# Queries projected transposed in pairs of token tiles, one-hot tables in the main loop's end, words unpacked ahead of the gate

**Profiler page.** How to read it: one execution, slowest core, us unless ns; L and a number is a source line. 1 busy time by engine, 2 the same in 40 slices (tenths; PEclk the granted TensorE clock), 3 DMA queues, 4 the chain that set the end, 5 groups by cost and what they waited for, 6 DMA issues and landing times. The chain is left out here.

```text
span 985.5 us, 16793 instructions
## 1 busy us (share of the span) xinstructions
PE 921.6 (94%) x4878; PEld 714.4 (72%) x4878; DVE 836.5 (85%) x1194; ACT 605.1 (61%) x1197; POOL 337.6 (34%) x299
## 2 busy tenths in 40 slices
PE   6899789999999999999999999999999868889996
PEld 5787567777777777777777777777777646656664
DVE  5998588889888888988988898898988878788885
ACT  6766477767776777777677677677767523323222
POOL 1331113332322424224234234324233344345443
PEclk9999989999999999999999999999999989999999
DMA  8630245454453453454454443444544030400001
GB/s 286 225 125 25 86 149 172 136 173 141 145 169 134 145 173 129 150 169 128 150 169 129 151 167 131 170 146 135 173 141 161 12 97 1 115 0 1 1 1 44
DMA packets 99175, 122.04 MB, mean 124 GB/s; under 512 B 8407, under 2 KB 75007, under 8 KB 99005
## 3 DMA queue, kind: packets, MB, share of 16 engines
q1 hardware_dynamic: 99133, 121.53, 38.0%
HBM read 120.07 MB, written 1.44 MB: 123 GB/s over the span
## 5 line engine op out<-in xcount | busy, mean ns | idle before, releaser
L41 PE MATMUL bank<-x_hi,w_hi 128*128 128x512 f32 x580 | 231.1, 398 | 16.5 <-DVE x_lo L446 7.7
L643 DVE SCALAR_TENSOR_TENSOR m_v<-bank,conv_w,m_v 128x510 f32<-128x510 f32 (+2 forms) x240 | 178.9, 746 | 71.1 <-ACT m_v L907 51.7
L41 PE MATMUL bank<-x_lo,w_hi 128*128 128x512 f32 x580 | 228.5, 394 | 0.0
L41 PE MATMUL bank<-x_hi,w_lo 128*128 128x512 f32 x580 | 227.7, 393 | 0.0
L1065 POOL TENSOR_TENSOR m_o_lo<-m_raw_o,m_o_hi 128x512 fp32r<-128x512 f32 x64 | 81.9, 1280 | 418.1 <-DVE m_y_lo L1010 411.2
L41 PEld LDWEIGHTS bank<-x_hi,w_hi 128*128 128x128 f32 x580 | 110.3, 190 | 41.5 <-DVE x_lo L446 7.7
L863 ACT ACTIVATE m_ex<-csb,ncs_tok 128x256 f32<-128x256 f32 x256 | 127.9, 499 | 11.7 <-DVE m_sc L937 11.4
L41 PEld LDWEIGHTS bank<-x_hi,w_lo 128*128 128x128 f32 x580 | 110.2, 190 | 24.0
L41 PEld LDWEIGHTS bank<-x_lo,w_hi 128*128 128x128 f32 x580 | 110.5, 191 | 22.9
L937 DVE TENSOR_TENSOR m_sc<-m_ex,cb 128x1536 f32<-128x1536 f32 x64 | 112.5, 1758 | 3.9 <-ACT m_ex L865 3.9
L41 PE MATMUL bank<-m_o_hi,m_y_hi 128*128 128x512 f32 x256 | 107.2, 419 | 1.6 <-DVE m_y_lo L1010 1.4
(11 more groups left out here) (226 smaller groups left out, 1660.4 us busy)
## 6 DMA issues: line engine op xcount, KB each, us to landing
raw_main<-in_w_main SPq DMA_DIRECT2D x66, 512.0 KB, 5.9
csb<-cs_rows SPq DMA_DIRECT2D x64, 512.0 KB, 3.8
csb<-cs_rows SPq DMA_DIRECT2D x64, 256.0 KB, 5.2
m_raw_o<-in_w_out SPq DMA_DIRECT2D x64, 256.0 KB, 5.9
raw<-in_w_side SPq DMA_DIRECT2D x17, 256.0 KB, 4.6
xt<-in_ctx_t SPq DMA_DIRECT2D x8, 256.0 KB, 4.4
k_t<-in_q_dn SPq DMA_DIRECT2D x8, 256.0 KB
feat<-in_ctx_tok SPq DMA_DIRECT2D x2, 768.0 KB, 7.2
```

The lines of the kernel that those rows point to most:

```text
L41: ins = nc.tensor.matmul(out, w, x, start=first and n == 0, stop=last and n == len(pairs) - 1, skip_group_check=extra)
L643: return nc.vector.scalar_tensor_tensor(out=v3[:, :, k:], in0=p3[:, :, 0:SEQ - k], scalar=w, in1=v3[:, :, k:], op0=ALU.mult, op1=ALU.add)
```

**Starting point.**

| what | value |
|---|---|
| median of 3 runs | 987.56 us (987.25 to 989.18) |
| the profiled execution's own time | 987.31 us |
| its span | 985.5 us |
| PE, DVE busy in the span | 94%, 85% |
| ACT, POOL busy in the span | 61%, 34% |
| main loop's end and attention, 775 to 845 us: PE, DVE busy | 53.40, 57.69 us of 70 |
| feed-forward loop, 866 to 953 us: PE, DVE busy | 79.90, 75.35 us of 87 |

**Task.**

```python
# cross attention (text: 4 tiles of 128 tokens; features: 2 contexts of 512 rows)
features_n = rmsnorm(features, fn_w)
Q = rmsnorm(text @ Wq.T + bq, qn_w)
K = rmsnorm(features_n @ Wk.T + bk, kn_w)
attended = softmax(Q @ K.T / sqrt(512)) @ features_n
# feed-forward, 512 -> 2 * 1376 -> 512
w_gu = sc[g_idx] * (nibbles - (zeros + 1)[g_idx])   # 4 groups; w_down likewise with 10
h = silu(x @ w_gate) * (x @ w_up)
out = h @ w_down
```

**Change tried.** Queries are projected with the weights as the stationary operand, for two token tiles at a time, and come out transposed; ScalarE adds the bias and squares, TensorE sums the squares over the features. The root is no longer multiplied into the query: it is the scale of the exponential and of the negated maximum. The query's norm weight is multiplied into the key's weight row earlier in the kernel. The one-hot tables take three operations each in place of four, on VectorE, in the main loop's end; the low halves of the first context's keys move from there to the attention stage. The last sum of squares is taken by TensorE from three tiles, without GpSimd's last two additions. In the feed-forward loop unpacking words and expanding them are separate functions, in another order, and the down weights have a words tile of their own.

```diff
@@ main loop's end: TensorE, VectorE, GpSimd
+            def last_squares():
+                pe.wait_ge(S["sq_sum"], 8 * GROUPS - 2)
+                pe.wait_ge(S["y_sq"], 8 * GROUPS)
+                pe.wait_ge(S["y_g"], 8 * GROUPS)
+                for tt in range(TT):
+                    ts = slice(tt * P, tt * P + P)
+                    for n, part in enumerate((sqa[:], sq[:, 0, :], sq[:, 1, :])):
+                        ins = nc.tensor.matmul(bank_y[:, 2 * tt:2 * tt + 2], part[:, ts], t["ones2"][:], start=(n == 0),
+                                               stop=(n == 2))
+                ins.then_inc(S["ss_mm"], 1)
...
-            for kt in range(KT):
-                dve.wait_ge(S["k_hi"], kt + 1)
-                nc.vector.tensor_tensor(x_lo[:, kt, :], t["k_t"][:, kt, 0:CTX], x_hi[:, kt, :].bitcast(F32),
-                                        ALU.subtract)
+            dve.wait_ge(S["ld_idx"], 64)
+            for n in range(3):
+                one_hot(nc, dve, t["hot"], raw, gate_th, "gu", 4, n)
             take_sums(GROUPS - 1)
+            one_hot(nc, dve, t["hot"], raw, gate_th, "dn", 10, 0)
             dve.wait_ge(S["rstd"], GROUPS + 1)
...
+            one_hot(nc, dve, t["hot"], raw, gate_th, "dn", 10, 1)
             normalize_in(nc, dve, ln_s, out_acc, ln, 0)
+            one_hot(nc, dve, t["hot"], raw, gate_th, "dn", 10, 2)
...
-                if O:
+                if O and not (isinstance(g, int) and g == GROUPS and j >= 1):
                     add_squares(*lag(g, j, 3))
@@ one_hot
-        ins = nc.vector.tensor_scalar(at, idx, 0.0, float(groups), ALU.is_lt, ALU.mult)
+        ins = nc.vector.tensor_scalar(at, idx, float(-groups), float(groups - 1), ALU.max, ALU.min)
     elif n == 1:
-        ins = nc.vector.tensor_tensor(at, idx, at, ALU.add)
-    elif n == 2:
-        ins = nc.vector.tensor_scalar(at, at, 0.0, float(groups - 1), ALU.max, ALU.min)
+        ins = nc.vector.tensor_scalar(rows, at, group[:, 0:1], None, ALU.is_equal)
     else:
-        ins = nc.vector.tensor_scalar(hot, at, group, None, ALU.is_equal)
+        ins = nc.vector.scalar_tensor_tensor(out=rows, in0=at, scalar=group[:, 1:2], in1=rows,
+                                             op0=ALU.is_equal, op1=ALU.add)
@@ attention: TensorE
-            def project(t):
-                row_product(bank_row[:], src_hi[:, t % 2], src_lo[:, t % 2], (S["src_lo"], t + 1), wq_hi, wq_lo)\
-                    .then_inc(S["proj"], 1)
+            def project(b, d):
+                pe.wait_ge(S["src"], 2 * b + 2)
...
+                out, ds = bank_q[d][:, 0:SEQ], slice(d * P, d * P + P)
                 for kt in range(KT):
+                    nc.tensor.matmul(out, wq_hi[kt][:, ds], src_hi[:, kt, :], start=(kt == 0), stop=False)
+                    nc.tensor.matmul(out, wq_lo[kt][:, ds], src_hi[:, kt, :], start=False, stop=False)
+                pe.wait_ge(S["src_lo"], 2 * b + 2)
+                for kt in range(KT):
+                    ins = nc.tensor.matmul(out, wq_hi[kt][:, ds], src_lo[:, kt, :], start=False, stop=(kt == KT - 1))
+                ins.then_inc(S["proj"], 1)
+            def sum_queries(b):
+                pe.wait_ge(S["ssq"], KT * b + KT)
+                pe.wait_ge(S["q_lo"], KT * b + 1)
+                for t in range(2):
+                    for d in range(KT):
+                        ins = nc.tensor.matmul(bank_sums(b)[:, 2 * t:2 * t + 2], sq[:, d, t * P:t * P + P], ones2[:],
+                                               start=(d == 0), stop=(d == KT - 1))
+                ins.then_inc(S["ssm"], 1)
@@ attention: ScalarE, VectorE
+            def keep_query(b, d):
...
+                nc.scalar.activation(q_hi[:, d, :], bank_q[d][:, 0:SEQ], ACT.Identity, bias=bq[:, d:d + 1])\
+                    .then_inc(S["q_t"], 1)
+                nc.scalar.activation(sq[:, d, :], bank_q[d][:, 0:SEQ], ACT.Square, bias=bq[:, d:d + 1])\
+                    .then_inc(S["ssq"], 1)
...
-                nc.scalar.activation(ex[:, t % 2, :], bank_sco[:], ACT.Exp, bias=nmax[:, t:t + 1],
-                                     scale=float(HID) ** -0.5, accum_out=ssum[:, t:t + 1]).then_inc(S["ex"], 1)
+                nc.scalar.activation(ex[:, t % 2, :], bank_row(t)[:], ACT.Exp, bias=nmax[:, t:t + 1],
+                                     scale=rq[:, t:t + 1], accum_out=ssum[:, t:t + 1]).then_inc(S["ex"], 1)
...
-            def bias(t):
-                nc.vector.tensor_tensor(qb[:, t % 2, :], bank_row[:], rows[:, 1, :], ALU.add).then_inc(S["qb"], 1)
-            def scale(t):
-                nc.vector.scalar_tensor_tensor(out=qb[:, t % 2, :], in0=qb[:, t % 2, :], scalar=rq[:, t:t + 1],
-                                               in1=rows[:, 0, :], op0=ALU.mult, op1=ALU.mult).then_inc(S["qn"], 1)
+            def low_key(kt):
+                nc.vector.tensor_tensor(key_lo[0][kt], k_t[:, kt, 0:CTX], key_hi[0][kt].bitcast(F32), ALU.subtract)\
+                    .then_inc(S["kb_lo"], 1)
+            def low_query(b, d):
+                nc.vector.scalar_tensor_tensor(out=q_lo[:, d, :], in0=bank_q[d][:, 0:SEQ], scalar=bq[:, d:d + 1],
+                                               in1=q_hi[:, d, :].bitcast(F32), op0=ALU.add, op1=ALU.subtract)\
+                    .then_inc(S["q_lo"], 1)
+            def mean(b):
+                nc.vector.tensor_scalar(msq[:, 2 * b:2 * b + 2], bank_sums(b)[:, 0:4:2], HID * RMS_EPS, None, ALU.add)\
+                    .then_inc(S["msq"], 1)
@@ attention: TensorE's list after
+            for d in range(KT):
+                project(0, d)
             transpose_x(2)
+            transpose_x(3)
+            sum_queries(0)
             score(0)
+            score(1)
+            for d in range(KT - 1):
+                project(1, d)
             transpose_exponential(0)
+            project(1, KT - 1)
+            transpose_exponential(1)
+            attend(0)
+            sum_queries(1)
+            attend(1)
...
@@ feed-forward loop: VectorE
+                if f + 1 < NF:
+                    words(2 * f + 3)
+                if f < NF - 1:
+                    words_down(f)
                 dve.wait_ge(S["g_th"], f + 1)
                 nc.vector.scalar_tensor_tensor(out=gate[0:m, b, :], in0=gate_th[0:m, b, :], scalar=1.0,
...
                 if f + 1 < NF:
-                    unpack_part(2 * f + 3)
+                    expand_part(2 * f + 3)
+                if f < NF - 1:
+                    expand_down(f)
                 dve.wait_ge(S["u_mm"], f + 1)
...
-                if f < NF - 1:
-                    unpack_down(f)
                 if f + 2 < NF:
                     unpack_part(2 * f + 4)
```

More of the change, by code:

```diff
@@ L71, in mamba @@
         d_row = sb("d_row", [P, HEADS])
-        neg_a = sb("neg_a", [P, 1])
-        dt_bias = sb("dt_bias", [P, 1])
+        columns = sb("columns", [P, 2])
+        neg_a, dt_bias = columns[:, 0:1], columns[:, 1:2]
         ones_row = sb("ones_row", [P, SEQ])
@@ L99, in mamba @@
         f_lo = sb("f_lo", [P, 2, HID], F32R)
-        rows = sb("k_rows", [P, 2, HID])
+        rows = sb("k_rows", [P, 3, HID])
         neg_half8 = sb("neg_half8", [P, 8])
@@ L103, in mamba @@
         kb = sb("kb", [P, 2, HID])
-        scratch = sb("scratch", [P, HID], BF16)
+        scratch = hot["gu"][0]
         th = sb("th", [P, 2, TOK])
@@ L186, in _ @@
                 load_side(2)
-                for n, name in enumerate(("kn_w", "bk")):
+                for n, name in enumerate(("kn_w", "bk", "qn_w")):
                     sp.dma_start(rows[:, n, :], dram[name].partition_broadcast(P)).then_inc(ld_rows_k, 16)
@@ L560, in _ @@
                     if g == 2:
-                        dve.wait_ge(ld_rows_k, 48)
+                        dve.wait_ge(ld_rows_k, 64)
+                        nc.vector.tensor_tensor(rows[:, 0, :], rows[:, 0, :], rows[:, 2, :], ALU.mult).then_inc(dt_dve, 1)
+                        dve.wait_ge(dt_dve, 11)
                     if g >= 2:
@@ L626, in mamba @@
             conv_w=conv_w, conv_b=conv_b, norm_w=norm_w, d_col=d_col, dt_tok=dt_tok, ncs_tok=ncs_tok, cb=cb, banks=banks,
-            raw=raw_main, csb=csb, k_t=k_t, ld_w=ld_w, ld_rows=ld_rows, w_hi=w_hi, w_lo=w_lo, sqa=sqa, v=v, first=first))
+            raw=raw_main, csb=csb, k_t=k_t, hot=hot, ld_w=ld_w, ld_rows=ld_rows, w_hi=w_hi, w_lo=w_lo, sqa=sqa, v=v, first=first))
     keep.close()
@@ L677, in main_loop @@
     rstd, ln, ln_s = t["rstd"], t["ln"], t["ln_s"]
-    names = ("k_hi rows mask gate_th gate_s x_th x_silu tr x_tok ex sc y_mm y_a y_g y_hi y_lo "
+    names = ("k_hi ld_idx rows mask gate_th gate_s x_th x_silu tr x_tok ex sc y_mm y_a y_g y_hi y_lo "
              "y_sq sq_sum o_hi o_lo o_mm ss_mm ms rstd acc_out").split()
@@ L738, in _ @@
             load_w(GROUPS, 1)
+            for m in ("gu", "dn"):
+                sp.dma_start(t["hot"][m][1][:], dram[f"group_{m}"]).then_inc(S["ld_idx"], 16)
             for j in range(3):
                 load_o(*lag(GROUPS, j, 3))
```

(196 more changed lines are left out.)

136 lines of the change are left out of this document (45 added, 91 removed).

**Predicted.** VectorE's serial list was taken to set the pace from the main loop's last tile to the first gate, TensorE nearly in the feed-forward loop; 5.5 + 2.5 = 8 us, 987.6 to 979.5 us, range 973.5 to 985.5 us.

**Effect.** Run time went down by 1.3%.

The changed kernel takes 975.55 us (median of 4 runs, 974.89 to 977.25), the kernel before 988.29 us in the same rounds. The ratio is 0.9874, with a 95% interval of 0.986 to 0.9888: 12.7 us faster. The profiled execution spans 973.4 us, 12.1 us less than before.

The account below looks back on a forecast made before the run.

Parts of the forecast that it names:

- Faster, 979.5 us, within 973.5 to 985.5 us: Whole kernel: from 987.6 to 979.5 us, 8 us less; chance 0.86 of being faster by over 0.2%.
- The loop, 0.25 to 0.3 us a turn: Feed-forward loop: unpacking moved ahead of the gate saves 0.25 to 0.3 us in each of nine turns, 2.5 us in all.
- The rival, unpacking of 2.76 us that delays every turn by a microsecond: Feed-forward loop: unpacking stretched ahead of the gate costs 9 us in all, kernel about 991 us; chance of slower 0.10.
- Attention, 5 to 6 us net: Attention stage: VectorE loses 16 to 18 us of work, TensorE becomes the limit; 5 to 6 us off, 2 us start deducted.
- The main loop's end, no change: Main loop's end barely moves: twelve small matmuls, about 3 us, cost about what the GpSimd sums they replace cost.

**Why the prediction was right in its direction and wrong in its terms.**

The main cause of the 12.7 us is the new order in the feed-forward loop. It takes 7.55 of the 12.1 us between the two profiled executions; put alone into the kernel before, it brought 988.3 to 981.8 us. Another 2.6 us come from the main loop, whose code is untouched but whose tiles moved in memory; the kernel before with only that move took 985.45 us. The rewritten attention stage, with the tables' cost ahead of it, gave almost nothing, 0.4 us between the same two executions.

**Faster, 979.5 us, within 973.5 to 985.5 us.** Direction and range held, but the sum of 5.5 us from attention and 2.5 us from the loop did not: the loop gave 5 us more than its term and attention 5 us less, and the 3.4 us of the main loop had no term. That the time fell into the range, 2 us above its lower end, is luck in so far as these misses cancelled.

**The loop, 0.25 to 0.3 us a turn: the step that failed.** In each turn of the kernel before, TensorE waited 0.68 us for VectorE to expand the up tile's words. Unpacking them ahead of the gate (the product with the tanh) was to save that wait, but to meet GpSimd's subtractions there and give back more than half of it by holding the gate. It did meet GpSimd: its four operations took 2.38 us, the down words another 0.47 us, and the gate began at 897.70 us, half a microsecond after its tanh had ended (896.59 + 0.60). But TensorE waits not for the gate; it waits for the expansion behind it, and the 0.93 us of unpacking were gone from between the two. In the turn before that one the expansion ended at 889.73 us and TensorE's gather followed at 889.87 us without a wait. From there the turn is TensorE's own list: 9.96 us, with TensorE busy throughout, in place of 10.72 us with 9.98 us busy. That is 0.76 us a turn, two and a half to three times the term; the first turn gave 1.5 us.

A second way to the same wait was not seen at all. The down weights' expansion, moved ahead of the hidden product, also moves GpSimd's subtractions of that product and of the down weights later, so that the next unpacking runs in 0.87 us where it had taken 2.76 us. In the kernel before that late unpacking delayed the tanh itself. Timeline of the kernel before: the late words' expansion ends at 893.71 us, ScalarE's copy of it follows, and the tanh starts only behind the copy, 0.29 us after TensorE's gate product had ended (893.59 + 0.40):

```profile
893.02 0.69 DVE L1645 TENSOR_TENSOR csb<-csb,bank 128x512 f32<-128x512 f32 x1
...
893.59 0.40 PE L41 MATMUL bank<-x_hi,a_gu_lo 128*128 128x512 f32 x1
893.74 0.63 ACT L1486 ACTIVATE a_gu_hi<-csb 128x512 fp32r<-128x512 f32 x1 [3.49 <-DVE csb L1645]
...
894.28 0.58 ACT L1546 ACTIVATE feat<-bank 128x512 f32<-128x512 f32 x1
```

With only the unpacking put back behind the gate, the turn was 10.42 us; with only the down weights put back, 9.98 us. Either move alone helps, and words ahead of the gate alone reach TensorE's floor.

**The rival, unpacking of 2.76 us that delays every turn by a microsecond.** The stretching came (2.38 us), the delay did not: the gate was held half a microsecond, and the turn had that room.

**Attention, 5 to 6 us net: wrong, it was 0.4 us.** VectorE's work was to fall until TensorE set the pace, and 2 us lost at the start were taken off. That cost was 2.44 us: the second table's last two operations (0.56 and 1.64 us) stand between the last root and the block. That TensorE would become the limit was right in the main: with three quarters of the sums of squares left out, 2.7 us of TensorE's work, the stage fell by 3.26 us. But the stage itself gave 2.80 us, where the forecast needs 7 to 8 us. TensorE's idle time in it fell from 13.97 to 8.57 us, and its busy time rose from 53.93 to 56.53 us. Part of the miss is that wide matmuls were priced at full clock. The first score ran at a mean granted clock of 0.62, in 4.50 us, where the second took 2.80 us at 1.00. It follows the sums, matmuls of two columns; with those cut to a quarter it ran at 1.00, in 3.00 us. Another attending product, behind 2.2 us of waiting, took 4.70 us at 0.64, where the next took 3.10 us at 1.00. Over the whole stage the mean clock was 0.88, against 0.92 before; if all the rest is time at the lower level (half speed), an estimate from these means is 15.6 against 10.9 us there (twice the missing share of 65.1 and 67.9 us). VectorE, as forecast, lost work, 9.4 us net of the key splits that came in (54.93 to 45.58 us), and it now waits for scores.

The 0.4 us is one pair of executions, and the old stage varies. In three more profiles of kernels that kept it, it took 67.57, 69.12 and 69.93 us, at mean clocks of 0.95, 0.90 and 0.88; the new one took 65.03 to 65.24 us at 0.88 in three profiles. At a like clock of 0.88 the new stage is thus 4.8 us shorter, 2.4 us with its start deducted, still less than half of the forecast. By this comparison of two profiles the clock accounts for some 2 us of the miss. For the rest, TensorE still stood idle for 8.57 us, with 2.2 us as the longest wait, for ScalarE's copy of transposed exponentials; the forecast had no term for such waits, and no run divides them further.

Three of the four key splits that came into the stage took about 1.4 us each, while GpSimd was subtracting; the first, before GpSimd began, took 0.68 us. That is the contention of the unpacking in another place. The Trainium skill, page "SBUF — State Buffer", section "Who interferes with whom", says that a VectorE instruction with two inputs from SBUF contends with a GpSimd instruction that reads SBUF, and one in a two-port mode contends with GpSimd, and that whichever issues first holds the shared ports for its whole length. The trace agrees for the splits, which have two inputs from SBUF, with 0.68 against 1.4 us. In the loop the unpacking took 0.87 against 2.38 us; that it ran in a two-port mode is not shown.

**The main loop's end, no change: nearly right.** The last root came 0.7 us sooner after the last tile: the squares' twelve matmuls took 2.8 us, about the 3 us forecast, but they no longer wait for GpSimd.

**The untouched main loop, not in the forecast at all.** From the first to the eighth root it took 3.4 us less, of which 0.7 us are the sooner squares. With nothing changed but the addresses of its tiles, the old kernel took 2.6 us less there, and 985.45 us in all against 988.32 us. TensorE's granted clock was 1.00 with either addresses, and it had the same matmuls, so the time of the matmuls themselves changed. Why these addresses are better for TensorE's matmuls is open; no run looked into it.

**What to carry to other kernels.**

Price a reordering by the operation that the bounding engine waits for, and not by the first one in front of it: an operation may be late by half a microsecond if what stood behind it has been moved away. When a shared resource stretches an operation, ask where each move puts both sides of the contention; here one move cleared the way of another unpacking. And where a change adds or moves tiles, untouched code can change its pace by half a per cent, so take its share from marks in both traces before crediting the change's own logic. Read a stage from more than one profile, with its granted clock: the old attention stage took from 67.57 to 69.93 us, and the loop's first turn lost 1.1 us to the clock in some runs and not in others.

**What was not expected of the hardware.**

The same main loop, instruction for instruction, took 83.84, 83.66 or 83.44 us per group of eight tiles, with its tiles at three sets of addresses, the second and third 32 bytes apart for most of them, all at a granted clock of 1.00. Matmuls of one operand pair took 395 ns in the first and 391 ns in the third.

TensorE's granted clock fell to its lower level, 1.2 of 2.4 GHz, at the first score, behind the sums of squares (16 matmuls of two columns in the trace), although TensorE had been busy 2.74 of the 2.80 us ahead of it. Three profiles with this attention stage show it alike, a mean of 0.62 over 4.50 us; with four such matmuls in place of 16 the clock stayed at full level. Narrow matmuls alone do not explain it: the second sums, again 16, in 1.84 us, were followed by an attending product at 1.00, and so were the 24 short ones at the main loop's end by wide matmuls at 1.00. What makes the difference is open.
